# FFN integers loaded into the room of their own halves, w_down's pairs taken into the first groups, factors flipped batch by batch

**Profile.** How to read it: one execution, slowest core, us unless ns; L and a number is a source line. 1 busy time by engine, 2 the same in 40 slices (tenths; PEclk the granted TensorE clock), 3 DMA queues, 4 the chain that set the end, 5 groups by cost and what they waited for, 6 DMA issues and landing times.

```text
span 335.2 us, 11905 instructions
## 1 busy us (share of the span) xinstructions
PE 304.5 (91%) x4945; PEld 238.4 (71%) x4945; DVE 259.4 (77%) x533; ACT 178.9 (53%) x382; POOL 213.1 (64%) x293
## 2 busy tenths in 40 slices
PE   0379998987999999999999999999999999989993
PEld 0167877985767777787777877778777866558982
DVE  2779999975686777595776879788777777879994
ACT  2665677773344444445454445443545444479991
POOL 6679898185888887678776768868777662200000
PEclk9999999999999999999999999999999999999999
DMA  7992053059878778696787967878687788001345
GB/s 231 339 366 69 4 172 143 3 179 371 364 268 332 259 297 312 244 389 222 318 316 259 386 221 314 305 268 356 232 355 271 293 345 330 25 1 62 128 150 168
DMA packets 21506, 81.01 MB, mean 242 GB/s; under 512 B 1479, under 2 KB 12619, under 8 KB 13259
## 3 DMA queue, kind: packets, MB, share of 16 engines
q1 hardware_dynamic: 19458, 77.47, 62.2%
q0 software_dynamic: 1840, 2.36, 2.4%
q10 hardware_dynamic: 152, 0.40, 0.4%
HBM read 75.50 MB, written 4.72 MB: 239 GB/s over the span
## 4 chain that ended last, share of the span: by engine, by line
PE 54%; DVE 18%; ACT 9%; POOL 7%; issue 6%; DMA 2%; SPq 0%; POOLq 0%; DVEq 0%
PE bank_c L315 14%; PE bank_p L315 11%; PE bank_g L315 10%; PE bank_u L315 9%; PE bank_d L315 9%; ACT vx L793 4%; ACT vx L785 3%; DMA res<-in_L_attn_x 2%; DVE sgh L1011 2%; DVE stats L825 2%; DVE hhl L1016 2%; DVE xT L845 2%; DVE vx L866 1%; ACT hhl L720 1%; POOL vhl L1235 1%
## 5 line engine op out<-in xcount | busy, mean ns | idle before, releaser
L315 PE MATMUL bank_d<-wd,hhl 128*128 128x256 f16 x384 | 84.3, 271 | 0.3 <-DVE hhl L1016 0.2
L315 PEld LDWEIGHTS bank_p<-wq,xT 128*128 128x128 f16 x1536 | 69.8, 98 | 16.2 <-issue 1.4
L315 PE MATMUL bank_p<-wq,xT 128*128 128x64 f16 x1536 | 79.0, 193 | 0.0
L315 PE MATMUL bank_g<-xT,wgu 128*128 128x512 f16 x192 | 66.2, 378 | 0.8 <-ACT sgh L714 0.8
L315 PE MATMUL bank_u<-xT,wgu 128*128 128x512 f16 x192 | 66.2, 378 | 0.7 <-DVE sgh L1011 0.7
L315 PEld LDWEIGHTS bank_c<-ybuf,bands 128*128 128x128 f16 x1024 | 51.8, 96 | 19.0 <-issue 2.5
L315 PEld LDWEIGHTS bank_c<-vhl,bands 128*128 128x128 f16 x1024 | 49.1, 96 | 18.4 <-issue 3.0
L315 PE MATMUL bank_c<-ybuf,bands 128*128 128x64 f16 (+3 forms) x1024 | 60.3, 184 | 2.1 <-issue 1.7
L315 PE MATMUL bank_c<-vhl,bands 128*128 128x64 f16 (+3 forms) x1024 | 57.3, 184 | 2.1 <-POOL vhl L1235 1.1
L720 ACT CAST hhl<-sgh 128x512 f16<-128x512 f32 x48 | 29.7, 619 | 50.4 <-DVE sgh L1011 50.4
L1229 POOL TENSOR_TENSOR vx<-vx,bias 128x512 f32<-128x512 f32 x32 | 37.5, 1172 | 29.4 <-DVE vx L866 29.4
(11 more groups left out here) (193 smaller groups left out, 554.6 us busy)
## 6 DMA issues: line engine op xcount, KB each, us to landing
bands<-taps_seq SPq DMA_DIRECT2D x64, 1024.0 KB, 8.3
out<-res SPq DMA_DIRECT2D x8, 512.0 KB, 3.5
res<-in_L_attn_x SPq DMA_DIRECT2D x3, 1024.0 KB, 16.1
res<-in_L_attn_x SPq DMA_DIRECT2D x2, 512.0 KB, 6.1
bands<-in_L_attn_W_in SPq DMA_DIRECT2D x1, 768.0 KB, 6.2
bands<-in_L_ffn_w_gate POOLq DMA_DIRECT2D x1, 768.0 KB, 10.6
bands<-in_L_ffn_w_up POOLq DMA_DIRECT2D x1, 768.0 KB, 13.6
vx<-in_L_ffn_w_down POOLq DMA_DIRECT2D x1, 768.0 KB, 15.5
```

The costliest lines, as they stand in the source:

```text
L315: return nc.tensor.matmul(o, w, m, start=start, stop=stop, skip_group_check=True)
```

**Timings so far.**

| | before |
|---|---|
| median of 3 runs | 337.95 us (337.05 to 338.35) |
| profiled execution, its own time | 336.99 us |
| its span | 335.2 us |
| TensorE matmul (PE) busy | 304.5 us, 91% |
| VectorE (DVE) busy | 259.4 us, 77% |
| GpSimd (POOL) busy | 213.1 us, 64% |
| ScalarE (ACT) busy | 178.9 us, 53% |
| granted TensorE clock | 1.00 throughout |

**Reference program.**

```python
xn = _layernorm(x)                      # first layernorm
# attention part: a Hyena operator of order 2
h = layernorm(xn, gamma, beta)          # second layernorm
proj = (h @ W_in + b_in)                # 256 -> 3 * 256
y = v = proj[..., 0, :]
for i, kern in enumerate((k0, k1)):     # causal convolution over tokens, one kernel per channel
    y = fft_conv(y, kern) * proj[..., i + 1, :]
attn = xn + y @ W_out + b_out
# FFN part, weights are integers -127..127 in int32, times 1/127
ffn = (silu(xn @ w_gate.T) * (xn @ w_up.T)) @ w_down.T
out = x + attn + ffn
```

**Patch.** The integers of w_gate and w_up are loaded into the bytes of wgu, and those of w_down into those of wd, the tiles that later hold their own float16 halves; both tiles get a layout in which one pair's integers and its two halves fill the same bytes. GpSimd issues these loads (four, not three) at its step 2, behind the first scales of batches 0 and 1, where it issued them ahead of these. The bands of v = 1 no longer wait for the pairs. The pairs 6 to 8 (w_down) move behind the first stage, into groups 0 and 1, at slots LAST + 6 * G + 0..5. The first stage has 44 steps, not 46. The factors are flipped at a step named for each batch, no longer 3 steps behind its first block. Further, what engine takes a block's normalising, reversing and eviction, at which step the statistics and small preparations run, and how many residuals GpSimd makes in each group.

```diff
-    V_LATE, V_EARLY = 6, 3
+    V_LATE, V_EARLY = 5, 3
-    LAST = 46
-    FLIP = 3
-    NORM = "AAAAAAPAAPPPPPVPPPVPAPPPPVPPPVPP"
-    REVERSE = "AAAAAVAAVAVAVAVAVVAAAAAAAAAAVVAA"
-    X1 = "VAAAVAAVVVVVVVAV"
-    PAIR_AT = (22, 24, 28, 31, 35, 40, 41, 43, 44)
-    STATS = {1: 1, 2: 2, 3: 1, 4: 4, 5: 1, 6: 2, 7: 1, 9: 3, 10: 2, 11: 1, 14: 4, 17: 2}
-    WHI, WLO, SDG, KMAX = 3, 3, 5, 6
-    BETA, BIAS = (8, 9, 10, 12, 14, 16), (11, 16)
-    MAXIMA = (5, 8, 9, 10, 11, 12, 13, 14, 15)
-    FLAG = 20
-    SCALES_1, SCALES_2 = (5, 11, 20), (5, 17, 24)
-    TAPS = (7, 10, 11, 12, 15)
-    ADD_BIAS, ROUND_V, SPLIT_V = (19, 20, 34, 37), (19, 23, 34, 37), (26, 28, 41)
+    LAST = 44
+    FLIPS = (6, 9, 13, 18, 26)
+    NORM = "AAAAAAAAPPAPVVPVVPVPAPVPPPPPAPPP"
+    REVERSE = "AAAAAVAAAAVAVAVAVAAAAAAAAAAVAAVV"
+    X1 = "AVAVAAAAVVVVVVVV"
+    STATS = {1: 4, 2: 1, 3: 1, 4: 2, 5: 2, 6: 1, 7: 2, 8: 4, 9: 1, 11: 1, 12: 1, 13: 1, 16: 3}
+    WHI, WLO, PLO, SDG, KMAX = 3, 4, 5, 4, 5
+    BETA, BIAS = (8, 10, 11, 14, 15, 17), (12, 17)
+    SCALES_1, SCALES_2 = (6, 14, 18), (2, 7, 8, 15, 24)
+    INTS = 2
+    TAPS = (7, 10, 11, 17, 19)
+    ADD_BIAS, ROUND_V, SPLIT_V = (19, 20, 36, 39), (20, 26, 34, 37), (26, 30, 36)
+    MAXIMA = (7, 8, 13, 13, 13, 13, 14, 15, 17)
+    FLAG_PE, FLAG_V = (18, 19), (18, 21, 24, 27)
+    PAIR_PE = (22, 25, 28, 33, 36, 41, 44, 46, 49)
+    PAIR_A = (22, 25, 28, 34, 37, 38, 44, 49, 51)
+    PAIR_V = (23, 25, 35, 38, 38, 41, 45, 50, 51)
+    RESIDUALS = (0, 2, 2, 3, 2, 3, 3, 2, 2, 2, 2, 2, 2, 2, 2, 0)
...
-        wgu = sb("wgu", [P, 2, KD, 2 * H], F16)
-        wd = sb("wd", [P, 2, HB, D], F16)
+        wgu = sb("wgu", [P, HB, 2, KD, 2 * P], F16)
+        wd = sb("wd", [P, HB // 2, 2, 2, D], F16)
...
-        gu_f = borrow("b1", band_flat[1], 2 * HB * D).rearrange("p (u d) -> p u d", d=D)
+        gu_f = wgu[:, :, :, :, :].rearrange("p q e k t -> p (q e k t)").bitcast(F32).rearrange("p (u d) -> p u d", d=D)
...
-        wd_f = borrow("x1", vx_flat[1], KD * H).rearrange("p (a h) -> p a h", a=KD)
+        wd_f = wd[:, :, :, :, :].rearrange("p j e u d -> p (j e u d)").bitcast(F32).rearrange("p (j a d) -> p j a d", a=KD, d=D)
...
-                        elif G == 0:
-                            sp.wait_ge(unit_tp, HB)
-                        else:
+                        elif G > 0:
                             sp.wait_ge(conv_mm[v], 2 * (G - 1) + h + 1)
...
-                if b - FLIP in CUTS:
-
-                    s = slice(b - FLIP, CUTS[batch_of(b - FLIP) + 1])
-                    pe.wait_ge(r2_ready, batch_of(b - FLIP) + 1)
+                if b in FLIPS:
+
+                    m = FLIPS.index(b)
+                    s = slice(CUTS[m], CUTS[m + 1])
+                    pe.wait_ge(r2_ready, m + 1)
                     mm(x_bank[b % 3][:, D:D + s.stop - s.start], flip, r2[:, s], True, True)
...
             def transpose_pair(q):
-                if PAIR_AT[q] > NB:
+                earlier = [p for p in range(q) if pair_bank(p) is pair_bank(q)]
+                if earlier:
+                    pe.wait_ge(unit_l, earlier[-1] + 1)
+                elif pair_bank(q) is w_bank:
+                    pe.wait_ge(flag_ready, 1)
+                else:
                     pe.wait_ge(xl_ready, NB)
...
+            def first_half(G, general):
+                n = SG * G - LATE
+                if G == NG - 2:
+                    find_wo_max()
+                prepare(LAST + 6 * G)
...
+            def second_half(G, general):
+                n = SG * G - LATE
+                project_beside(G, n + 1, general)
+                prepare(LAST + 6 * G + 3)
...
+            def prepare(slot):
+
+                for i in range(9):
+                    if MAXIMA[i] == slot:
+                        integer_max(i)
...
+                for q in range(PAIRS):
+                    if PAIR_V[q] == slot:
+                        split_pair(q)
...
-            pool.wait_ge(x_loaded[0], 16)
-            pool.dma_start(gu_f[:, 0:HB, :], w_gate.rearrange("(u p) d -> p u d", p=P)).then_inc(int_loaded[0], 16)
-            pool.dma_start(gu_f[:, HB:2 * HB, :], w_up.rearrange("(u p) d -> p u d", p=P)).then_inc(int_loaded[1], 16)
-            pool.dma_start(wd_f[:, :, :], w_down.rearrange("(a p) h -> p a h", p=P)).then_inc(int_loaded[2], 16)
+            def load_integers():
+                pool.dma_start(gu_f[:, 0:HB, :], w_gate.rearrange("(u p) d -> p u d", p=P)).then_inc(int_loaded[0], 16)
+                pool.dma_start(gu_f[:, HB:2 * HB, :], w_up.rearrange("(u p) d -> p u d", p=P)).then_inc(int_loaded[1], 16)
+                for a in range(KD):
+                    pool.dma_start(wd_f[:, :, a, :], w_down[a * P:(a + 1) * P, :].rearrange("p (j d) -> p j d", d=D)).then_inc(int_loaded[2], 16)
+
             first_scales(0)
             first_scales(1)
-            second_scales(0)
-            second_scales(1)
-            split_input_weights()
-            for b in range(4, LAST):
+            for b in range(2, LAST):
+                if b == INTS:
+                    load_integers()
                 if b in SCALES_1:
                     first_scales(SCALES_1.index(b) + 2)
                 if b + 2 < NB and NORM[b + 2] == "P":
                     normalise(b + 2)
                 if b in SCALES_2:
-                    second_scales(SCALES_2.index(b) + 2)
+                    second_scales(SCALES_2.index(b))
+                if b == PLO:
+                    split_input_weights()
...
-                first, n = (3 * G - 2, 3) if G < 4 else (2 * G + 2, 2)
-                return range(first, first + n) if 0 < G < NG - 1 else ()
+                first = 1 + sum(RESIDUALS[:G])
+                return range(first, first + RESIDUALS[G])
```

More of the change, by code:

```diff
@@ L77, in hyena_ffn_kernel @@
     PAIRS = 3 * HB // 2
+    FOLD_AT = [HB * chunk + HB + 1 for chunk in range(NCHUNK - 1)]
     W = 2 * K
@@ L237, in pair_src @@
             j = q - HB
-            return wd_f[:, :, j * D:(j + 1) * D], c(C_SC + 2)
+            return wd_f[:, j, :, :], c(C_SC + 2)
         def pair_bank(q):
-            return w_bank if PAIR_AT[q] <= NB else x_bank[q % 3]
+            if PAIR_PE[q] < NB:
+                return w_bank
+            return x_bank[q % 3] if q < HB else (w_bank, x_bank[2])[q % 2]
         def pair_dst(q, e):
             if q < HB:
-                return wgu[:, e, :, 2 * q * P:2 * (q + 1) * P]
-            j = q - HB
-            return wd[:, e, 2 * j:2 * j + 2, :]
+                return wgu[:, q, e, :, :]
+            return wd[:, q - HB, e, :, :]
         def nth(table, b, who):
@@ L440, in first_stage @@
                     project_x1(p)
-                if b in PAIR_AT:
-                    transpose_pair(PAIR_AT.index(b))
+                prepare(b)
+            def prepare(slot):
+                if slot == FLAG_PE[0]:
+                    pe.wait_ge(pm_ready, 1)
+                    pe.wait_ge(bias_ready, 2)
+                    nc.tensor.transpose(w_bank[:, 0:P], pmw[:, :], ident32[:, :]).then_inc(pm_tp, 1)
+                if slot == FLAG_PE[1]:
+                    pe.wait_ge(rm_ready, 1)
+                    mm(w_bank[:, 0:16], ones[:, :], dgm[:, 0:16], True, True).then_inc(max_mm, 1)
+                for q in range(PAIRS):
+                    if PAIR_PE[q] == slot:
+                        transpose_pair(q)
             def ffn_part(n, i, general):
@@ L450, in ffn_part @@
                 terms = [(0, 0), (1, 0)] + ([(0, 1)] if general else [])
+                if n == 0 and i == 0:
+                    pe.wait_ge(unit_h, HB)
+                    pe.wait_ge(unit_l, HB)
                 if i < 8:
@@ L458, in ffn_part @@
                         e, f, k = steps[j]
-                        last = mm(o[:, :], wgu[:, f, k, u * P:(u + 1) * P], xT[:, 2 * e + k, tok], j == 0, j == len(steps) - 1)
+                        last = mm(o[:, :], wgu[:, u // 2, f, k, (u % 2) * P:(u % 2 + 1) * P], xT[:, 2 * e + k, tok], j == 0, j == len(steps) - 1)
                     if i % 4 == 3:
@@ L466, in down_part @@
                 h = n % HB
+                if n == 0 and i == 0:
+                    pe.wait_ge(unit_h, PAIRS)
+                    pe.wait_ge(unit_l, PAIRS)
                 if i == 0:
@@ L476, in down_part @@
                     e, f = terms[j]
-                    last = mm(o, hhl[:, n % 3, e, t * P:(t + 1) * P], wd[:, f, h, :], h == 0 and j == 0 and t % 2 == 0,
+                    last = mm(o, hhl[:, n % 3, e, t * P:(t + 1) * P], wd[:, h // 2, f, h % 2, :], h == 0 and j == 0 and t % 2 == 0,
                               h == HB - 1 and j == len(terms) - 1)
@@ L489, in convolve_beside @@
                 for i in range(CG):
+                    if v == 1 and i == CH:
+                        prepare(LAST + 6 * G + 4)
                     conv_channel(G, v, i)
@@ L500, in convolve_ahead, with project_beside @@
                     ffn_part(n, i, general)
-            def project_beside(banks, n, general):
```

(105 more changed lines are left out.)

47 lines of the change are left out of this document (12 added, 35 removed).

**Effect.** Faster: a run takes 1.1% less time than it did.

The changed kernel takes 333.99 us (median of 4 runs, 333.21 to 334.37) against 337.5 us before on the same chip (4 runs, 336.92 to 338.35): a ratio of 0.9893, 95% interval 0.9866 to 0.992, so 3.5 us faster. The profiled execution took 333.88 us, its span is 332.0 us.

What follows compares the result with a forecast made beforehand. Behind the first 24 us TensorE was taken as nearly always busy, so only its idle time could be won: 1.3 + 0.8 + 1.7 + 0.8 = 4.6 us, giving 333.4 us, range 330.4 to 336.6.

Steps and rivals of the forecast that it cites:

- The bands: Group 0, second half of the v = 1 bands: loads some 15 us earlier end TensorE's 1.68 us stand; 1.7 us won.
- GpSimd in group 1: Group 1: two residuals on GpSimd, not three, shrink TensorE's 1.1 us wait behind its v split by about 0.8 us.
- The seam: Between block stage and group 0: moving w_down's transposes ends TensorE's wait for a DVE split between pairs; 0.8 us won.
- The head: First 24 us: FFN loads issued after both batches' first scales and factors flipped at block 6; 1.3 us won.
- The slow case of the forecast: Late GpSimd loads hold up W_in's split and integer maxima; blocks shift 3 us beyond gains, about 340.5 us; slower 0.06.

**Why the prediction came near, with one term wrong.**

The words used here: the bands are strips of convolution taps that each convolution (v = 0 and v = 1 of a group) needs loaded; a pair is a set of four 128x128 transposes of FFN integers, which VectorE splits afterwards; the seam is the stretch between the block stage and group 0; a residual is a 128-token block of x that GpSimd scales and adds b_out to, for the end; the head is the first 24 us.

**The outcome and its main cause.** The kernel went from 337.5 to 333.99 us (ratio 0.9893, 0.9866 to 0.992). The largest part comes from the bands of v = 1 no longer waiting for the room in which the FFN integers stood. Before, their load could be issued at 68.79 us, and TensorE stood 1.68 us at 79.00 us; after, it is issued by 53.8 us, TensorE passes the same place at 76.48 us with no stand, and group 0's v = 1 is 1.84 us shorter from its first half to its second. With that wait alone put back into the changed kernel the stand was there again, at 1.82 us, and the kernel took 336.7 us, 2.7 us more (give or take 1.2). The rest comes from w_down's pairs and from a residual less on GpSimd in group 1. Measured from the last block's transposes to the last FFN step's silu the changed kernel is 3.56 us shorter, about the whole difference between the medians; for the block stage in front nothing is left over. The prices of the three moves put back one at a time, 2.7, 1.5 and 1.3 us, add up to 5.5, more than the 3.5 won. Each is uncertain by 1.2 to 1.4 us, and 1.30 us of idle time in the profile of the first has no cause that the profile shows; by the traces they are 1.8, 1.15 and 1.2 us, which is still 0.6 more than the 3.56. How much of that is the three overlapping and how much is other moves of the diff (which engine takes a block's normalising or eviction, at which step the small preparations run) is not known, as those were not tried one by one.

**The bands: right.** The forecast was 1.7 us, read from the stand of 1.68 us. The trace gives 1.84. It stays: with the wait put back, the FFN steps from 92 to 154 us lie 1.7 to 1.9 us later, so no other engine's chain takes it up.

**GpSimd in group 1: the right move, the wrong wait, and the size too small.** The forecast was that one residual less takes 0.8 us off TensorE's waits behind GpSimd's split of v. Those waits stayed (1.1 us before, 0.9 after). What went are the waits where the second convolution of group 1 begins and behind it: 0.4 us for ScalarE's rounding, 0.3 for its silu, 0.2 for VectorE, behind GpSimd's gating, which began at 88.79 us before, as the third of three residuals ended, and at 85.01 us after. From group 1's start to the third FFN step's silu the kernel is 1.32 us shorter. With three residuals put back in group 1 (and the number in groups 2, 5 and 6 changed to keep the sum) waits of 0.3, 0.3 and 0.2 us were there again, the way from the second silu to the third was 1.22 us longer and the kernel took 335.18 us for 333.99. A residual is 0.56 + 0.73 us in the rows: the price was about its own length, as it lay in the chain. So the 0.8 us was read from a wait that hardly changed, and that a gain of this order came all the same is luck.

**The seam: right in kind, and smaller on balance.** The forecast was 0.8 us, TensorE's wait for VectorE's split between two pairs (a second such wait, 0.26 us for the next bank, stood right behind it and was not counted). Group 0 in fact begins 1.53 us sooner behind the last block, and two pairs' transposes come back out of groups 0 and 1 (0.46 and 0.51 us of delay), which leaves 0.56. Put back alone, the move is worth more: with the three w_down pairs ahead of group 0 and a first stage of 46 steps, on three banks in turn, the changed kernel took 335.28 us, 1.5 us more (give or take 1.4), and its trace shows TensorE waiting 0.57 and 0.34 us for VectorE's splits at the seam and 0.52 us at group 1's start. VectorE leaves the block stage with splits of w_gate and w_up still to do, and with the pairs there the w_down splits follow at once (71.23 to 73.5 us) and the first work of group 0 stands behind them. With two banks in place of three the same move cost 2.6 us.

**The head: wrong.** The forecast was 1.3 us, from a batch of x that VectorE waited for, and from the flip of the factors (a small product on TensorE) that the fourth block's transposes (block 3, counted from 0) stood behind. In the two profiles the block stage ended 0.39 us later than before (63.42 for 63.03 us). A single profile cannot tell 0.39: five profiles whose work up to there is the same (the changed kernel, and it with the bands' wait, the residuals, or the pairs on two or on three banks put back) have 63.42, 63.90, 62.45, 64.70 and 63.48 us. What weighs more is that the 3.56 us behind the last block leave nothing of the 3.5 us for the head. Three steps failed:
- The wait of 2.37 us for the second batch of x was laid to the first integer load under way. With the loads moved behind it the wait is 2.47 us, and with them moved back in front 2.59: they do not hold this batch up. They do hold up a later one. With the loads in front VectorE waited 1.51 us for it, and the large loads of x took 16.1 us, not 11.0.
- The flip did leave the way of the fourth block (18.32 to 16.60 us), but the next thing in the chain was as late as ever. GpSimd's issues of loads (15.23 to 18.65 us) pushed its second scales and its split of W_in back, and TensorE stood 2.39 us for that split; the first projection began at 22.96 for 22.89 us. The prediction named this cost and netted it too low. With the loads issued early, that half of the split began 1.55 us sooner.
- An earlier first projection did not shorten the kernel. With the loads issued early it began at 21.60 us, 1.36 us sooner, and the kernel took 334.04 us for 333.99 (by the ratios 0.4 us dearer, give or take 1.4). TensorE ran its 128x256 matmuls in 0.23 us there until 27.1 us, where the changed kernel had 0.11 us from about 26.3 us on. And VectorE was busy for some 40 of the first 50 us in all three kernels. Windows of the changed one (PE, PEld, DVE, ACT, POOL busy; granted clock, DMA share, GB/s):

```profile
0.00:24.00 24.00, 8.32 (x39) 5.96 (x40) 15.92 (x58) 13.95 (x27) 15.51 (x32) 1.00 1.11 309
24.00:50.00 26.00, 24.91 (x270) 20.54 (x268) 24.12 (x78) 17.31 (x39) 22.04 (x40) 1.00 0.21 44
```

VectorE (third number) sums to 40.04 us here, to 40.16 in the kernel before and to 40.40 with the early loads. The changed kernel did 1.45 us more of it than the kernel before by 24 us and then idled 1.16 and 0.56 us for casts of ScalarE that waited for TensorE; the one with early loads idled 1.51 us for x. Whether TensorE's slow pace or VectorE's fullness holds the block stage in the end stays open. Filling TensorE's waits in the head with idle transposes, 14 and 8 of them, was to tell, but it raised the pace for a moment only (1.40 us for 2.56 at 16.83 us), the pace was slow through the projection, and the kernel took 335.31 us, 1.3 us more. Nor do single profiles tell: with the pairs put back on three banks block 7 came 0.85 us later than in the changed kernel and the last block 0.06 later, on two banks 0.95 and 1.28.

**The sum.** 1.3 + 0.8 + 1.7 + 0.8 = 4.6 us was forecast; the traces give -0.39 + 0.56 + 1.84 + 1.32, and a last -0.16 behind group 1, which is 3.2 us of span (335.2 to 332.0). So the time came 0.6 us from the forecast in part by luck: 1.7 us missed in the head were partly made up for by 0.5 us more in group 1 than was forecast, and by the kernel before taking 337.5 us, not 337.95. The slow case of the forecast, 3 us on top, would be 341 us, not 340.5; nothing else rests on it.

**What to carry to other kernels.**

When a buffer is borrowed for a short-lived input, look at what is waiting to be loaded into it: the price is not the buffer's traffic but the stand of the engine at the first use of the late load, and where that engine is full behind it, the stand is paid to the end. A wait that ends early in a chain pays only as far as the next wait; before counting it, find what releases the engine next and whether the change moves that one too, or puts more work in front of it. Work taken from a slack engine at the moment when it stands in the chain was worth its full length here, though the sum of its work stayed the same. And the start of a kernel can differ from execution to execution by more than a change in it is worth (the same block stage ended at 62.45 to 64.70 us in five profiles), so a small gain there wants many runs, not one profile of each kernel.

**What the runs showed of the hardware.**

TensorE's pace in the head is half of the later one, and the clock column shows it in some profiles only. The windows of the changed kernel have 1.00 in the column of the granted clock, that is the 2.4 GHz level throughout, and so have those of the kernel before, yet the same 128x256 float16 matmuls take 0.23 us each until some moment between 26 and 29 us and 0.11 us behind it (in the kernel before twelve of them in 2.75 us at 24.89 us, six in 0.82 us at 28.34). In two of the eight profiles the column does fall. These are the windows of the kernel with three residuals in group 1, whose head is that of the changed kernel:

```profile
0.00:24.00 24.00, 8.34 (x40) 6.03 (x41) 16.07 (x58) 13.88 (x27) 15.66 (x32) 0.83 1.09 310
24.00:50.00 26.00, 24.90 (x270) 20.59 (x269) 24.16 (x79) 17.47 (x40) 22.05 (x40) 0.96 0.21 45
```

In windows of 1 us it reads 0.50, the 1.2 GHz level, from 16 to 26 us, behind a stand of TensorE from 12.1 to 16.45 us, and 1.00 from 27 us on; the twelve matmuls at 25.76 us took 1.66 us, as fast as in the changed kernel (1.70), whose column says 1.00. With the idle transposes it reads 1.00 to 18 us, 0.50 from 19 to 28 us and 1.00 from 29 us (TensorE had made the twelve one-column matmuls and two transposes before the fall, and the projection before the rise), which fits the twelve that took 1.40 us at 16.83 us and the twelve that took 2.75 at 25.89. So where the column falls it agrees with the matmuls, and a 1.00 at the start of a kernel does not say that the clock was full. The Trainium skill says in "TensorE: Matmul & The Clock Gate", section "What's actually happening", that TensorE's clock is halved by default and that activity releases it; the trace agrees in the two paces. The same page warns, in "Seeing it yourself", that the recorded clock events have been seen to be unreliable; the 1.00 beside the halved pace agrees with that too.

The moment of the rise differs between executions with the same work: in the five profiles with the changed kernel's head and its order of work up to there, the twelve matmuls took 1.70, 2.08, 1.66, 2.75 and 2.59 us and block 7's transposes came at 27.46, 27.64, 27.26, 28.41 and 28.31 us.

The issue of a load by GpSimd took 0.73 to 1.09 us of its time (1.08 us for w_gate's, 0.83 for w_up's, 1.51 for w_down's two), so four of them are 3.4 us in the middle of its chain.
